# One joint sort of two token chunks for the last layer's experts

## The chip, the cores and the metric

The kernel runs on one core of one Trainium2 chip. The metric is the device time of one execution in microseconds. Three executions of the kernel before are known, and their median is the time that counts. The profile is of one further execution.

## The reference

2048 tokens of width 128 pass through four layers, each an attention-like part and a feed-forward part. The change is in the last feed-forward part, a mixture of eight experts of which each token uses two:

```python
    def _L3_ffn_ref(x, gate_w, w1, w3, w2):
        TOP_K = 2
        logits = jnp.einsum('btd,de->bte', x, gate_w)
        probs = jax.nn.softmax(logits, axis=-1)
        expert_weights, expert_indices = jax.lax.top_k(probs, TOP_K)
        expert_weights = expert_weights / expert_weights.sum(-1, keepdims=True)
        E = w1.shape[0]
        out = jnp.zeros_like(x)
        for i in range(E):
            wi = jnp.where(expert_indices == i, expert_weights, 0.0).sum(-1)
            h = jax.nn.silu(jnp.einsum('btd,df->btf', x, w1[i])) * jnp.einsum('btd,df->btf', x, w3[i])
            out = out + jnp.einsum('btf,fd->btd', h, w2[i]) * wi[..., None]
        return out
...
    h = _layernorm(x, axis=-1) * (1 + cb) + sb
    x = x + gb * _L3_ffn_ref(h, L3_ffn_gate_w, L3_ffn_w1, L3_ffn_w3, L3_ffn_w2)
```

The part ahead of it in the same layer holds a state-space recurrence along the sequence, with 16 states for each of 128 channels.

## The kernel before

The tokens are cut into four chunks of 512, and every engine's program is made of one strand per chunk (c = 0 to 3) and one for set-up; the string ORDER says, token by token, which engine issues the next piece of which strand, so work of different chunks and layers is interleaved in a fixed order. In the last experts each chunk of 512 tokens has 1024 (token, expert) pairs. They are sorted by expert and each expert's share is padded to whole tiles of 128 rows, which needs at most NJ = (1024 + 8 x 127) // 128 = 15 tiles per chunk, so all 15 are always computed: 60 for the kernel. GpSimd sends the normalised rows into a DRAM buffer by indirect DMA in sorted order (`send`), the sync queue reads them back tile by tile, and for each tile GpSimd fetches that expert's 768 KB of weights into a ring of four buffers (`fetch`). The results go to DRAM and come back by indirect DMA (chunk 3, the last one, builds its first eight tiles and returns its last seven by matrix products instead). Chunk c + 1's recurrence needs chunk c's last states, so chunks reach the last experts one after the other, and the tiles of an early chunk are interleaved with the earlier parts of the later ones.

Of the kernel before, what the change touches and what calls it, by code (L numbers as in the profile page):

```python
# [33 lines left out]
    "tyytyojkkkopopeppplfmaoomaflrrfoalmnqarfqnafnrqoaahsokaaqqkksekkkkfrsgskskkfieacofoeffhoaaaahokkeykaccfkkkaafhdkfckiaaio"  # L34
    "hockjajccfkkmaafjkbfmkamkgddofciogaaodokcfccimpmcmomchhmmbbmmkocgbmhmkccgchobmkbbppllblbbpllpblllgcoclhflcccllmmcghhcmcm"
    "bmhccgcohcmchmmhhcccmmcmocmtdmcncchmbbbnhmmgcggcchhhccmbhbbllmcclchcbhclclllbmddghbbnbgrggdmeabfpbblmpakaallnmfarrboffrb"
    "flrathlaallkkaffkafkdfkaanfaoogkkbbkbgkkggadfanddffnnnfanibfdillfaanabfbbkgdpkgbkkadkakdfbkiddlankidngakandnfnakqdikfcla"
    "ahaaalflddkqiiqidddnqnqdngdnandpdnaainnnbkagddfpdfiaaaaaffakfkaapkkdkdipdaiiidfdddnnfdnfdndfndnddikidkdndnnikdkdiikidkdd"
    "dniakinafdafafaaffadkdikddkikaaapafkaaffafafdfaaniafsaaanfpaaaaflnqqfnasksfsskibpkaakkgkgkakbbfpfbfbggbbllgbglbgllaagaaa"
    "agflllbblkfblbkbgkagkgkgkbpgbbkbaapgglqlbblagllllbblfblbbblfdlfbbbfggbglfbbiqkkblkkbbqbbbgkkgblgkkbbgqglalblflaqafafaafg"  # L40
    "agakgkkfagkcrkrlcclhkclpphhlchlpccpflcmlbhhmmpagbmfbmgmchahgakkahbffmmfmbbmmgaaffccffbkfclffckfchlchhcclhcgkkqbbbhlffbkh"
    "bbhmfrmgabmglcggmccgmchmchbmmmagmfmcahcccccffcmffhbbragccffamcfkkkfkfarhhaakfkkaahkffafakfkkafffkafkcccfcckkfkhcmhfmaarm"
    "famffakfcckkffkffmfarakckkkahakahhakbhbbbmqbbbbgmmgmgagbmkklkbbqllklkbmlllcqmgbbalfbbgbbggalgbklhlkcqclhkchlppbbhlplphfq"
    "cccbmmmmracccfggaghakkmagkckkkfkgakcckfflhlaklhhckklfclhlkaklhalfakkkbfkakfbfkbkgaggaakakakkkkkakkkakkkkkbkkkagbbkkkbkal"
    "kkkalklcckgkckkkckkkubbrucccccclhklhpphlcmphpqkqfqccrhpaqmcfmgmmaarmhamqccmhahkcccchkkfhammaakakamckfkkpccrmfkpmbfcpgkmg"
    "kamharafhpbhahlkfbphbkakgfagpmfbbmggpafmgampggbkagggallglffpkgbkggpagmfbgpllgkbgamfgpblgmbgmaglgcllglbbhclkchkkchgkcchll"
    "kbbgklbfblckgkbmgallgbmggcbflgalgllbkgmggbglbglhbllkgbggclgmbglsgdsllblmibddlimibnrrdlkribprdphllddlppnpdniirclilnbdngnh"
    "bicflddldlhicmqqmahncnfqnnqngdadkidkbiikddgdkdikbfikkchllhgbklgllbillilglbslllgngbnllglblllbkgbllbgnbnlnbblncnhnbkkhlblh"
    "llhmhhbllhllhlblhlhlllblmllbllmmmblllllcclhllclhlhlcllhcvvlhhcmhhammhlcchmqqahmhmmaqamfqfkcckhcgkkcmhqkchmmchkhhmbamgkah"
    "lmhmbbhdghmbildfbnldfbliclchlclhcmmchmhchhmdhmchmmchnbbmmcnbmclgblqdcigddimdqddmmmmandklpcbhsbkgkqcglddfmqmdmnrrlbiiarbr"  # L50
    "shkdddddlpicndlhlgcsiddqmgmihmhmcqmmbmhbmmdgmmmgqhnahqnakanaffnaksalafabkikpbikfalgqbliaafbkkipbkakgganqfnaaqlfapbmgmaqm"
    "mmcnkbkfaanflcmchlkclpnchkckfakampmhaalfakkafkcnpclnmdmcclgdlialmbkidgkcikpbpmmclppmfldlddimpmaimmdfmqqcnqnqqagmmmakkafn"
    "bnsfammgmambkfbllblfdddllfkgdlffkfllddlkillkbbgkgkbildliilldiklnaaiakabflplbbbkgadlgflbqlgbkbglbflqbblkbgbllgbqbkgfblglb"
    "flqablblblgbkkgbqbgbglalafblqfalagkbpbglabplkdgqaaillbfkqadkffakbfdflpakaiddpilddddiksilkqaqnfakdqffqkfgkpaanaddpkfsknaq"
    "kfadnffkffnpckipkaaiasanikfbkcfnfkgafbnipkbfmblpgmlbgmmamagmdlmgkbgmaliakggakfddldgddkffflfpldkpllkaasaanlddfkfkfnkdnnnb"
    "bbbkinbanfliapflibbpikgaqilkfplbggbbasglgngclqnnbqclbbnglglbkggalglqlbbqbngmbnmngmnllbglgldgkqldqimldlibidmgkbibbmlddkgd"
    "plpbmbgnbgbdplgpfqmmwwqganbfllagnlibblggdbnbglqkqgklkbflbgbngbgblglqlqkgnkbslsklsbgsbkikallgmgsdlgirqgldikrlrdkrnqhkdlkq"
# [12 lines left out]
    "chnnscnnccsndhcindrdimsmddminmdicnnccchndmmwdiciddmdidnccnnchndmdiddididncnncndsmmdiwddidisdnnnsndrdixxdididndnnxndssidd"  # L70
    "mssidmsndnsdniddiddmnsddnniddmsddnnidnddiddmnwidnnxdddnidnndsdddnndinddnddndidndndddidndnndddidndnddnnndnnnx"
# [109 lines left out]
def build(nc, x_d, cs_d, w3_d, pk, temps, out_d):  # L181
    from contextlib import ExitStack
    ctx = ExitStack()
    with ctx:
# [39 lines left out]
        edge = sb("edge", [128, 16])  # L224
# [26 lines left out]
        d_rows = [[sem(f"d_l{c}{j}") for j in range(4)] for c in range(NC)]  # L251
# [97 lines left out]
        def p2_vector(s, q, e):  # L349
# [39 lines left out]
            e.tensor_scalar(edge[:, :], V["iota"], 128.0, None, ALU.mult)  # L389
# [5 lines left out]
            e.tensor_scalar(slots[:, :], edge[:, :], V["pio"], None, ALU.add)  # L395
# [57 lines left out]
        def p0_sync(s, q, e):  # L453
# [20 lines left out]
            for c in range(NC):  # L474
                e.dma_start(sx[c].rearrange("(p n) d -> p n d", n=NJ), brow2[:, :].unsqueeze(1).broadcast_to([128, NJ, 128])).then_inc(d_blank[c], 16)
# [1585 lines left out]
        over = [min(4, NJ - 4 * k) for k in range(4)]  # L2061
        XT3, OUT3, Z3, U3 = (6, 7, 8, 9), (3, 4, 5, 6), (10, 1), (0, 2)
# [9 lines left out]
        home3 = (T[0][2], T[0][3])  # L2072
        ones3 = T[1][10][:, 0:128]

        def ring_slot(c, j):

            if c < LAST:
                n = c * NJ + j
# [3 lines left out]
            return 0, j % 4, (LAST * NJ - j % 4 + 3) // 4 + j // 8 + 1  # L2082
# [6 lines left out]
        def product3(c, j):  # L2089
            return T[1][8 + j % 2] if c == LAST else T[c][U3[j % 2]]  # L2090
# [4 lines left out]
        def l3f_tensor(s, q, e):  # L2095
# [563 lines left out]
```

## Time and profile before

| | before |
|---|---|
| device time, median of 3 (lowest to highest) | 1275.29 us (1269.32 to 1275.55) |
| device time of the profiled execution | 1260.86 us |
| span of the profiled execution | 1259.1 us |
| TensorE matmuls busy | 1128.0 us, 90% of the span |
| VectorE busy | 902.0 us, 72% |
| ScalarE busy | 697.0 us, 55% |
| GpSimd busy | 510.6 us, 41% |
| mean granted TensorE clock | 0.93 of full speed |
| DMA | 76.86 MB in 39838 packets |

A busy time is the time in which an engine had work in hand; the rest of the span it waited. PE is TensorE's matmuls, PEld its weight loads, DVE VectorE, ACT ScalarE, POOL GpSimd. The granted clock is a share of full speed. The shares are averages over stages that differ, so they are read stage by stage.

### The profile page before, as it was taken

Reading aid. Unit: us, or ns where it says so; the run is one execution under the profiler, and the core shown is the slowest. Engines: PE = TensorE matmul, PEld = TensorE weight load, DVE = VectorE, ACT = ScalarE, POOL = GpSimd, SP = SyncE. Lnnn points to the kernel's source line nnn. Section 1 sums busy time; section 2 is a strip of 40 time slices with the busy share of each in tenths; the row PEclk is TensorE's granted clock in tenths of the full one; section 3 lists DMA queues with packets and bytes.
Section 4 is the critical chain, followed back from the end, with each engine's and each line's share of the span. In section 5 each row is a group of like instructions: output and inputs, shape, how many; then the busy total and the mean of one; then the engine's idle time right before and its main releaser. Section 6 shows DMA issues by size and latency. Waiting matters only on the chain.

```text
span 1259.1 us, 15646 instructions
## 1 busy us (share of the span) xinstructions
PE 1128.0 (90%) x5494; PEld 714.2 (57%) x5494; DVE 902.0 (72%) x2074; ACT 697.0 (55%) x1167; POOL 510.6 (41%) x482
## 2 busy tenths in 40 slices
PE   7999999899999999999999776899998978639977
PEld 6765544355445574655544323597776746318967
DVE  4856437556658857779799998685688799956554
ACT  4575666876735755745676544653424777425221
POOL 2322123212225220065238455663276366584372
PEclk8999999999999879999999875898999989659999
DMA  8500000000000000000000000425323302046673
GB/s 266 194 1 1 1 1 0 1 1 1 1 17 1 1 1 1 18 1 1 1 1 1 0 0 17 149 87 180 126 82 101 109 16 97 16 127 217 236 254 118
DMA packets 39838, 76.86 MB, mean 61 GB/s; under 512 B 3281, under 2 KB 29009, under 8 KB 39249
## 3 DMA queue, kind: packets, MB, share of 16 engines
q0 software_dynamic: 10688, 51.39, 11.9%
q1 hardware_dynamic: 29072, 24.48, 6.1%
q8 instruction: 44, 0.72, 0.2%
q14 instruction: 34, 0.27, 0.1%
HBM read 65.30 MB, written 10.55 MB: 60 GB/s over the span
## 4 chain that ended last, share of the span: by engine, by line
PE 55%; DVE 13%; ACT 11%; POOL 10%; issue 6%; DMA 5%; POOLq 0%; SPq 0%; DVEq 0%; ACTq 0%
PE ps L894 7%; PE ps L2161 5%; PE ps L1469 4%; PE ps L2169 3%; PE ps L1278 2%; DVE own L2027 2%; PE ps L1287 2%; PE ps L668 2%; DMA g_f<-w,slot 2%; PE ps L856 2%; POOL sx L2414 2%; POOL own L2051 2%; PE ps L654 2%; POOL own L2446 1%; PE ps L1589 1%
## 5 line engine op out<-in xcount | busy, mean ns | idle before, releaser
L894 PE MATMUL ps<-own,g_f 128*128 128x512 f32 x320 | 146.1, 597 | 1.1 <-DVE own L1103 1.1
L1221 POOL TENSOR_TENSOR own<-own 128x512 f32<-128x512 f32 x32 | 43.4, 1355 | 162.4 <-PE ps L894 92.1
L894 PEld LDWEIGHTS ps<-own,g_f 128*128 128x128 f32 x320 | 59.1, 191 | 66.8 <-issue 58.4
L2027 DVE TENSOR_TENSOR_SCAN own<-own,carry 128x512 f32<-128x512 f32 x48 | 77.2, 1608 | 20.4 <-POOL own L2051 17.1
L2051 POOL TENSOR_TENSOR own<-own 128x512 f32<-128x512 f32 x32 | 51.9, 1622 | 77.6 <-ACT own L1977 77.6
L1931 PE MATMUL ps<-own,g_c 128*128 128x512 f32 x64 | 45.2, 795 | 40.7 <-POOL own L2057 40.5
L2238 ACT ACTIVATE own<-ps 128x512 f32<-128x512 f32 x60 | 35.7, 596 | 79.6 <-PE ps L2161 79.0
L1968 ACT ACTIVATE own<-own,Acol 128x512 f32<-128x512 f32 x64 | 45.2, 714 | 56.4 <-PE ps L1931 56.2
L2352 DVE TENSOR_TENSOR own<-ps,own 128x512 f32<-128x512 f32 x60 | 41.1, 684 | 47.1 <-PE ps L2161 40.2
L526 ACT ACTIVATE own<-xs,sm 128x128 f32<-128x128 f32 x128 | 52.5, 482 | 31.1 <-POOL sm L518 31.0
L1887 POOL TENSOR_TENSOR own<-own 128x512 f32<-128x512 f32 x32 | 43.6, 1365 | 55.4 <-DVE own L1861 51.7
L2161 PE MATMUL ps<-own,g_f 128*128 128x128 f32 x400 | 54.9, 289 | 5.7 <-DMA g_f<-w,slot 5.0
L1469 PE MATMUL ps<-g_l,own 128*128 128x512 f32 x128 | 59.9, 609 | 0.0
L2161 PEld LDWEIGHTS ps<-own,g_f 128*128 128x128 f32 x400 | 51.5, 203 | 12.7 <-DMA g_f<-w,slot 5.8
L2411 POOL DMA_INDIRECT early<-w,slot x27 | 29.0, 1074 | 71.1 <-PE ps L2169 54.7
L2161 PE MATMUL ps<-own,early 128*128 128x128 f32 x432 | 55.9, 279 | 2.0 <-DMA early<-w,slot 1.4
L2161 PEld LDWEIGHTS ps<-own,early 128*128 128x128 f32 x432 | 52.3, 194 | 5.0 <-DMA early<-w,slot 2.0
L1354 ACT ACTIVATE own<-ps 128x512 f32<-128x512 f32 x64 | 37.4, 585 | 31.8 <-PE ps L1271 28.4
L1713 POOL TENSOR_TENSOR own<-own 128x512 f32<-128x512 f32 x32 | 48.1, 1506 | 12.9 <-ACT carry L1619 12.5
L1388 DVE SCALAR_TENSOR_TENSOR own<-ps,own 128x512 f32<-128x512 f32 x64 | 42.8, 684 | 9.3 <-ACT own L1357 9.0
L2057 POOL TENSOR_TENSOR own<-own 128x512 f32<-128x512 f32 x32 | 47.7, 1492 | 3.3 <-DVE own L2031 3.3
L1103 DVE TENSOR_TENSOR own<-own 128x512 f32<-128x512 f32 x32 | 27.0, 842 | 30.7 <-PE ps L894 27.9
(480 smaller groups left out, 3095.3 us busy)
## 6 DMA issues: line engine op xcount, KB each, us to landing
sx<-brow SPq DMA_DIRECT2D x4, 960.0 KB, 10.4
so<-own SPq DMA_DIRECT2D x11, 256.0 KB, 5.0
own<-sx SPq DMA_DIRECT2D x10, 256.0 KB, 4.8
g_l<-p_l SPq DMA_DIRECT2D x1, 2449.0 KB, 13.6
g_f<-p_f SPq DMA_DIRECT2D x1, 2223.5 KB, 9.1
own<-cs SPq DMA_DIRECT2D x8, 256.0 KB, 3.0
g_l<-p_l SPq DMA_DIRECT2D x1, 1866.0 KB, 10.9
g_l<-t_wmod SPq DMA_DIRECT2D x1, 1152.0 KB, 10.3
```

Source lines behind the costliest of these rows:

```text
L526: m = e.activation(tl(T[c][0], i), xs[:, 4 * c + i, :], ACT.Identity, bias=nm[:, i:i + 1], scale=rs[:, i:i + 1])
L894: x = e.matmul(s.bank["V%d%d%d" % (it, k, cc)][:, :], ew2[:, m, 128 * cc:128 * cc + 128], gm, start=False, stop=m == 3)
L1221: e.tensor_tensor(R.gm[m % 2], R.g[m], R.mask[k][m], ALU.mult).then_inc(*s.pool.up("m%d%d%d" % (it, k, m)))
L1469: m = e.matmul(p[:, :], tl(T[c][6 + k], i), w21[:, k, 512 * half:512 * half + 512], start=k == 0, stop=k == 1)
L1713: e.tensor_tensor(st, st, T[c][6], ALU.mult).then_inc(*s.pool.up("q%d" % (n - 1)))
L1887: e.tensor_tensor(g, T[c][FU[m % 3]], T[c][FT[m % 2]], ALU.mult).then_inc(*s.pool.up("m%d" % m))
L1931: e.matmul(s.bank["Y"][:, :], V["ident"], T[c][AH[(2 * k) % 4]], start=k == 0, stop=k == 7).then_inc(*s.pe.up("Y%d" % k))
L1968: e.activation(T[c][AH[n % 4]], dt, ACT.Exp, scale=Acol[:, n:n + 1]).then_inc(*s.act.up("A%d" % n))
L2027: e.tensor_tensor_scan(H, A, H, init, ALU.mult, ALU.add).then_inc(*s.dve.up("H%d" % n))
L2051: e.tensor_tensor(b, b, T[c][6], ALU.mult).then_inc(*s.pool.up("B%d" % n))
L2057: e.tensor_tensor(a, a, T[c][AH[(2 * k + 1) % 4]], ALU.add).then_inc(*s.pool.up("sum%d" % k))
L2161: m = e.matmul(tl(p, f), tl(w, f), x, start=True, stop=True)
```

## The change

Chunks 0 and 1 are sorted together. Their 2048 pairs need at most (2048 + 8 x 127) // 128 = 23 tiles in place of 2 x 15 = 30, so the kernel computes 53 tiles in place of 60, and fetches weights 53 times. Strand 1 does the joint ranking, all 16 sends and the 23 tiles; strand 0 leaves after its own selection of experts and only collects and adds its rows at the end. No row is sent until both chunks' slots are known. The number of sends (8 per 512 tokens) and of returns stays. The tiles' rows, inputs and products of strand 1 use buffers of chunk 0 and chunk 1. Each indirect send or return of the joint pair is a piece of its own in the order, where eight followed each other in one piece. The whole ORDER string is another one, for all layers of the kernel and not only the last.

```diff
--- before.py
+++ after.py
@@ the interleaving list @@
 ORDER = (
...
 )
...
         slots = sb("slots", [128, 16])
-        smb = [sb(f"smb{c}", [128, 64], BF16) for c in range(NC)]
+        smb01 = sb("smb0", [128, 128], BF16)
+        smb = [smb01[:, 0:64], smb01[:, 64:128]] + [sb(f"smb{c}", [128, 64], BF16)[:, :] for c in (2, 3)]
+        where01 = sb("where01", [128, 24], U32)
         slot = [sb(f"slot{c}", [128, 24], U32) for c in range(NC)]
         decay = sb("decay_sb", [128, 1])
-        sx = [nc.dram_tensor(f"sx{c}", (NJ * 128, D), F32, kind="Internal").ap() for c in range(NC)]
-        so = [nc.dram_tensor(f"so{c}", (NJ * 128, D), F32, kind="Internal").ap() for c in range(NC)]
+        TILES = [0, (4 * W + 8 * 127) // 128, NJ, NJ]
+        sx = [None] + [nc.dram_tensor(f"sx{c}", (TILES[c] * 128, D), F32, kind="Internal").ap() for c in range(1, NC)]
+        so = [None] + [nc.dram_tensor(f"so{c}", (TILES[c] * 128, D), F32, kind="Internal").ap() for c in range(1, NC)]
         banks = Banks([ctx.enter_context(nc.psum_tensor(f"ps{i}", [128, W], F32)) for i in range(8)])
...
-        d_rows = [[sem(f"d_l{c}{j}") for j in range(4)] for c in range(NC)]
+        d_rows = [[sem(f"d_l{c}{j}") for j in range(6 if c == 1 else 4)] for c in range(NC)]
...
             q.wait_ge(*P.pool("zero"))
-            for c in range(NC):
-                e.dma_start(sx[c].rearrange("(p n) d -> p n d", n=NJ), brow2[:, :].unsqueeze(1).broadcast_to([128, NJ, 128])).then_inc(d_blank[c], 16)
+            for c in range(1, NC):
+                n = TILES[c]
+                e.dma_start(sx[c].rearrange("(p n) d -> p n d", n=n), brow2[:, :].unsqueeze(1).broadcast_to([128, n, 128])).then_inc(d_blank[c], 16)
...
-        over = [min(4, NJ - 4 * k) for k in range(4)]
-        XT3, OUT3, Z3, U3 = (6, 7, 8, 9), (3, 4, 5, 6), (10, 1), (0, 2)
+
+        over = [[min(4, n - 4 * k) for k in range((n + 3) // 4)] for n in TILES]
+        XT3, OUT3, Z3, U3 = ([None] + [[T[c][i] for i in homes] for c in range(1, NC)] for homes in ((6, 7, 8, 9), (3, 4, 5, 6), (10, 1), (0, 2)))
+        ROW3 = [None] + [[T[c][2 + k] for k in range(4)] for c in range(1, NC)]
+        GET3 = [[T[1][2], T[1][3]], [T[1][4], T[1][5]], [T[2][7], T[2][8]], [T[0][2], T[0][3]]]
+        XT3[1], OUT3[1], Z3[1], U3[1], ROW3[1] = T[1][2:8], T[0][2:8], T[0][8:10], [T[0][10], T[1][8]], T[0][2:8]
 
 
...
             if c < LAST:
-                n = c * NJ + j
+                n = j if c == 1 else TILES[1] + j
                 return 0, n % 4, n // 4 + 1
             if j % 8 < 4:
                 return 1, j % 4, j // 8 + 1
-            return 0, j % 4, (LAST * NJ - j % 4 + 3) // 4 + j // 8 + 1
+            return 0, j % 4, (TILES[1] + TILES[2] - j % 4 + 3) // 4 + j // 8 + 1
...
+            if c == 0:
+                return
             p = banks.take(s, q, "rank", (s.dve, "at"))
             q.wait_ge(*P.dve("route"))
+            if c == 1:
+                q.wait_ge(*ST[7][0].dve("ohb"))
             q.wait_ge(*s.dve("ohb"))
-            b = smb[c]
-            e.matmul(p[:, 0:64], trib[:, :], b[:, :], start=True, stop=False)
-            for k in range(1, 8):
-                e.matmul(p[:, 8 * k:64], oneb[:, 0:128], b[:, 0:64 - 8 * k], start=False, stop=k == 7)
-            for k in range(8):
-                m = e.matmul(p[:, 64:72], oneb[:, 0:128], b[:, 8 * k:8 * k + 8], start=k == 0, stop=k == 7)
+            b = smb01[:, :] if c == 1 else smb[c]
+            n = 128 if c == 1 else 64
+            e.matmul(p[:, 0:n], trib[:, :], b, start=True, stop=False)
+            for k in range(1, n // 8):
+                e.matmul(p[:, 8 * k:n], oneb[:, 0:128], b[:, 0:n - 8 * k], start=False, stop=8 * k + 8 == n)
+            for k in range(n // 8):
+                m = e.matmul(p[:, n:n + 8], oneb[:, 0:128], b[:, 8 * k:8 * k + 8], start=k == 0, stop=8 * k + 8 == n)
             m.then_inc(*s.pe.up("rank"))
...
+        def added3(s, q, e, w):
+            c = s.c
+            yield
+            q.wait_ge(d_back[c], 128)
+            for i in range(4):
+                xi = xs[:, 4 * c + i, :]
+                e.scalar_tensor_tensor(out=xi, in0=tl(GET3[c][0], i), scalar=w[:, 0, i:i + 1], in1=xi, op0=ALU.mult, op1=ALU.add).then_inc(*s.dve.up("f%d" % i))
+            for i in range(4):
+                xi = xs[:, 4 * c + i, :]
+                yield
+                q.wait_ge(*s.dve("f%d" % i))
+                e.scalar_tensor_tensor(out=xi, in0=tl(GET3[c][1], i), scalar=w[:, 1, i:i + 1], in1=xi, op0=ALU.mult, op1=ALU.add).then_inc(*s.dve.up("x" if i == 3 else "y%d" % i))
             yield
 
         def l3f_vector(s, q, e):
...
+            if c == 0:
+                yield from added3(s, q, e, w)
+                return
             p = s.bank["rank"]
-            more = z[:, 300:332].rearrange("p (e n) -> p e n", e=8)
-            rows, end, first = z[:, 332:340], z[:, 340:348], z[:, 348:356]
-            at = z[:, 364:428].rearrange("p (g n) -> p g n", g=8)
-            yield
+            n, groups = TILES[c], 16 if c == 1 else 8
+            most = 8 if c == 1 else 4
+            if c == 1:
+                zj, parts = T[1][9], [z[:, 160:224]]
+                over3, at = zj[:, 0:8 * n], zj[:, 192:320]
+                more, rows, end, first, slotf, which = zj[:, 320:384], zj[:, 384:392], zj[:, 392:400], zj[:, 400:408], zj[:, 408:424], zj[:, 424:424 + n]
+            else:
+                over3, at = z[:, 490:490 + 8 * n], z[:, 364:428]
+                more, rows, end, first, slotf, which = z[:, 300:332], z[:, 332:340], z[:, 340:348], z[:, 348:356], z[:, 356:364], z[:, 428:428 + n]
+            more = more.rearrange("p (e n) -> p e n", e=8)
+            over3 = over3.rearrange("p (j n) -> p j n", j=n)
+            at = at.rearrange("p (g n) -> p g n", n=8)
             q.wait_ge(*s.pe("rank"))
-            e.tensor_tensor(more, p[:, 64:72].unsqueeze(2).broadcast_to([128, 8, 4]), edge[:, 0:4].unsqueeze(1).broadcast_to([128, 8, 4]), ALU.is_gt).then_inc(*s.dve.up("more"))
+            e.tensor_tensor(more, p[:, 8 * groups:8 * groups + 8].unsqueeze(2).broadcast_to([128, 8, most]), edge[:, 0:most].unsqueeze(1).broadcast_to([128, 8, most]), ALU.is_gt).then_inc(*s.dve.up("more"))
             yield
...
             e.tensor_reduce(slotf, at, AX.X, ALU.add).then_inc(*s.dve.up("at2"))
             yield
             q.wait_ge(*s.dve.now())
-            e.tensor_scalar(slot[c][:, 8:8 + NJ], which, V["pio"], None, ALU.add).then_inc(*s.dve.up("where"))
-            e.tensor_copy(slot[c][:, 0:8], slotf).then_inc(*s.dve.up("slot"))
+            e.tensor_scalar(where01[:, 0:n] if c == 1 else slot[c][:, 8:8 + n], which, V["pio"], None, ALU.add).then_inc(*s.dve.up("where"))
+            if c == 1:
+                e.tensor_copy(slot[0][:, 0:8], slotf[:, 0:8])
+            e.tensor_copy(slot[c][:, 0:8], slotf[:, groups - 8:groups]).then_inc(*s.dve.up("slot"))
             at8 = z[:, 364:428].rearrange("p (j g) -> p j g", j=LATE)
-            slotk = slotf.rearrange("p (i k) -> p k i", k=2)
+            slotk = slotf[:, 0:8].rearrange("p (i k) -> p k i", k=2)
...
                     elif j == 0 and c < LAST:
-                        q.wait_ge(d_sent[c], 128)
+                        q.wait_ge(d_sent[c], 256 if c == 1 else 128)
                     elif j == 0:
...
+        def collected3(s, q, e):
+            c = s.c
+            f = max(c, 1)
+            q.wait_ge(d_out3[f], 32 if c == LAST else 16 * len(over[f]))
+            for i in range(4):
+                for k in range(2):
+                    if i or k:
+                        yield
+                    at = smu[c][:, 2 * i + k:2 * i + k + 1] if c == LAST else slot[c][:, 2 * i + k:2 * i + k + 1]
+                    e.indirect_dma_start(tl(GET3[c][k], i), None, so[f][0:128 * LATE] if c == LAST else so[f], bass.IndirectOffsetOnAxis(ap=at, axis=0)).then_inc(d_back[c], 16)
...
                 elif j >= 4:
-                    q.wait_ge(*ST[7][c - 1].pe("o%d" % (NJ - 1)))
-                elif c in (1, 2):
-                    q.wait_ge(*ST[7][c - 1].pe("o%d" % (NJ - 4 + j)))
+                    q.wait_ge(*ST[7][c - 1].pe("o%d" % (TILES[c - 1] - 1)))
+                elif c == 2:
+                    q.wait_ge(*ST[7][1].pe("o%d" % (TILES[1] - 4 + j)))
                 else:
                     for k in range(NC):
-                        q.wait_ge(*ST[5 if c else 1][k].dve("x"))
-                e.indirect_dma_start(ring3[lane][i], None, w3_d.rearrange("e p n -> (e p) n"), bass.IndirectOffsetOnAxis(ap=slot[c][:, 8 + j:9 + j], axis=0)).then_inc(d_ring[lane][i], 16)
-
-            def send(g):
-                e.indirect_dma_start(sx[c], bass.IndirectOffsetOnAxis(ap=slot[c][:, g:g + 1], axis=0), tl(T[c][0], g // 2), None).then_inc(d_sent[c], 16)
-
+                        q.wait_ge(*ST[5 if c == LAST else 1][k].dve("x"))
+                e.indirect_dma_start(ring3[lane][i], None, w3_d.rearrange("e p n -> (e p) n"), bass.IndirectOffsetOnAxis(ap=where01[:, j:j + 1] if c == 1 else slot[c][:, 8 + j:9 + j], axis=0)).then_inc(d_ring[lane][i], 16)
+
+            def send(b, g):
+                e.indirect_dma_start(sx[c], bass.IndirectOffsetOnAxis(ap=slot[b][:, g:g + 1], axis=0), tl(T[b][0], g // 2), None).then_inc(d_sent[c], 16)
+
+            if c == 0:
+                yield
+                q.wait_ge(*ST[7][1].dve("slot"))
+                yield from collected3(s, q, e)
+                yield
+                return
             q.wait_ge(d_blank[c], 16)
             q.wait_ge(*s.act("xn"))
             if c < LAST:
                 q.wait_ge(*s.dve("slot"))
-                for g in range(8):
-                    send(g)
+                if c == 1:
+                    q.wait_ge(*ST[7][0].act("xn"))
+                for b in ((0, 1) if c == 1 else (c,)):
+                    for g in range(8):
+                        if b != (0 if c == 1 else c) or g:
+                            yield
+                        send(b, g)
             yield
             q.wait_ge(*s.dve("where"))
             for j in range(3):
...
-                q.wait_ge(d_sent[c], 128)
-                if c == LAST and k == 3:
-                    q.wait_ge(*s.pe("X4"))
-                e.dma_start((later3[k - 2] if c == LAST else T[c][2 + k])[:, 0:128 * n].rearrange("p (j d) -> p j d", j=n),
-                            sx[c][512 * k:512 * k + 128 * n].rearrange("(j p) d -> p j d", p=128)).then_inc(d_rows[c][k], 16)
-            for j in range(NJ + 1):
-                if j and (j % 4 == 0 or j == NJ) and (c < LAST or j <= LATE):
-                    k = (j - 1) // 4
-                    n = over[k]
-                    yield
-                    q.wait_ge(*s.dve("o%d" % (j - 1)))
+            if c:
+                for k in range(2 if c == LAST else 0, len(over[c])):
+                    n = over[c][k]
+                    yield
+                    q.wait_ge(d_sent[c], 256 if c == 1 else 128)
+                    if c == LAST and k == 3:
+                        q.wait_ge(*s.pe("X4"))
+                    e.dma_start((later3[k - 2] if c == LAST else ROW3[c][k])[:, 0:128 * n].rearrange("p (j d) -> p j d", j=n),
+                                sx[c][512 * k:512 * k + 128 * n].rearrange("(j p) d -> p j d", p=128)).then_inc(d_rows[c][k], 16)
+                for k in range(2 if c == LAST else len(over[c])):
+                    n = over[c][k]
+                    yield
+                    q.wait_ge(*s.dve("o%d" % (4 * k + n - 1)))
                     e.dma_start(so[c][512 * k:512 * k + 128 * n].rearrange("(j p) d -> p j d", p=128),
-                                T[c][OUT3[k]][:, 0:128 * n].rearrange("p (j d) -> p j d", j=n)).then_inc(d_out3[c], 16)
+                                OUT3[c][k][:, 0:128 * n].rearrange("p (j d) -> p j d", j=n)).then_inc(d_out3[c], 16)
             yield
             q.wait_ge(*s.dve("x"))
             e.dma_start(ov[:, 4 * c:4 * c + 4, :], xrows(c)).then_inc(landed["out"], 16)
```

## Rows read from the trace of the kernel before

**Rows 1.** Busy time by stage: stretch, length, each engine's busy us, clock, DMA share, GB/s.

```profile
800.00:850.00 50.00, 44.80 (x352) 39.99 (x350) 34.90 (x80) 27.24 (x47) 30.22 (x30) 0.93 0.41 139
850.00:900.00 50.00, 47.10 (x256) 34.35 (x256) 30.66 (x110) 18.30 (x33) 12.85 (x16) 0.93 0.39 129
950.00:1000.00 50.00, 46.61 (x281) 34.73 (x280) 40.21 (x102) 29.72 (x47) 25.48 (x28) 1.00 0.29 97
1050.00:1100.00 50.00, 37.83 (x189) 22.80 (x189) 47.22 (x85) 29.30 (x55) 27.63 (x21) 0.82 0.14 43
```

**Rows 2.** Chain that ended last, chunk 0's tiles: start us, us, what.

```profile
825.10 0.99 PE ps L2169 x8
826.09 1.79 PE ps L2161 x16
```

**Rows 3.** Timeline of GpSimd: the first send of chunk 0, then of chunk 1.

```profile
790.07 1.24 POOL L2414 DMA_INDIRECT sx<-own,slot  x1 [2.37 <-DVE slot L2289]
835.27 1.04 POOL L2414 DMA_INDIRECT sx<-own,slot  x1 [0.16 <-issue]
```

More of the change, by code:

```diff
@@ L473, in p0_sync @@
             q.wait_ge(*P.pool("zero"))
-            for c in range(NC):
-                e.dma_start(sx[c].rearrange("(p n) d -> p n d", n=NJ), brow2[:, :].unsqueeze(1).broadcast_to([128, NJ, 128])).then_inc(d_blank[c], 16)
+            for c in range(1, NC):
+                n = TILES[c]
+                e.dma_start(sx[c].rearrange("(p n) d -> p n d", n=n), brow2[:, :].unsqueeze(1).broadcast_to([128, n, 128])).then_inc(d_blank[c], 16)
             yield
@@ L2115, in turned @@
                 q.wait_ge(d_rows[c][k], 16)
-                for i in range(over[k]):
-                    m = e.transpose(tl(p, i), tl(later3[k - 2] if c == LAST else T[c][2 + k], i), V["ident"])
+                for i in range(over[c][k]):
+                    m = e.transpose(tl(p, i), tl(later3[k - 2] if c == LAST else ROW3[c][k], i), V["ident"])
                 m.then_inc(*s.pe.up("XT%d" % k))
@@ L2138, in summed @@
                 for i in range(4):
-                    m = e.matmul(tl(p, i), tl(back3[j - LATE], i), tl(T[c][OUT3[j // 4]], j % 4), start=j == LATE and i == 0, stop=j == NJ - 1 and i == 3)
+                    m = e.matmul(tl(p, i), tl(back3[j - LATE], i), tl(OUT3[c][j // 4], j % 4), start=j == LATE and i == 0, stop=j == NJ - 1 and i == 3)
                 m.then_inc(*s.pe.up("Y%d" % j))
             if c < LAST:
-                for k in range(4):
+                for k in range(len(over[c])):
                     yield
@@ L2170, in down @@
                 m.then_inc(*s.pe.up("o%d" % j))
-            for j in range(NJ + 1):
+            for j in range(TILES[c] + 1):
                 if c == LAST:
@@ L2214, in l3f_scalar @@
             if c < LAST:
-                for k in range(4):
+                for k in range(len(over[c])):
                     yield
@@ L2221, in l3f_scalar @@
                     gathered(j)
-            for j in range(NJ + 1):
+            for j in range(TILES[c] + 1):
                 if c == LAST:
@@ L2271, in l3f_vector @@
             yield
-            over3 = z[:, 490:490 + 8 * NJ].rearrange("p (j n) -> p j n", j=NJ)
-            which = z[:, 428:428 + NJ]
-            slotf = z[:, 356:364]
             q.wait_ge(*s.dve.now())
-            e.tensor_tensor(over3, end.unsqueeze(1).broadcast_to([128, NJ, 8]), edge[:, 0:NJ].unsqueeze(2).broadcast_to([128, NJ, 8]), ALU.is_le).then_inc(*s.dve.up("over"))
-            e.tensor_tensor(at, p[:, 0:64].rearrange("p (g n) -> p g n", g=8), first.unsqueeze(1).broadcast_to([128, 8, 8]), ALU.add).then_inc(*s.dve.up("at"))
+            e.tensor_tensor(over3, end.unsqueeze(1).broadcast_to([128, n, 8]), edge[:, 0:n].unsqueeze(2).broadcast_to([128, n, 8]), ALU.is_le).then_inc(*s.dve.up("over"))
+            e.tensor_tensor(at, p[:, 0:8 * groups].rearrange("p (g n) -> p g n", n=8), first.unsqueeze(1).broadcast_to([128, groups, 8]), ALU.add).then_inc(*s.dve.up("at"))
             yield
@@ L2334, in l3f_vector @@
                 e.tensor_copy(smu[c][:, 0:8], clip).then_inc(*s.dve.up("clip"))
-            for j in range(NJ + 1):
+            for j in range(TILES[c] + 1):
                 if c == LAST and j == NJ - 1:
@@ L2340, in l3f_vector @@
                         xi = xs[:, 4 * c + i, :]
-                        e.scalar_tensor_tensor(out=xi, in0=tl(home3[0], i), scalar=near[:, 0, i:i + 1], in1=xi, op0=ALU.mult, op1=ALU.add).then_inc(*s.dve.up("f%d" % i))
-                if j < NJ:
+                        e.scalar_tensor_tensor(out=xi, in0=tl(GET3[c][0], i), scalar=near[:, 0, i:i + 1], in1=xi, op0=ALU.mult, op1=ALU.add).then_inc(*s.dve.up("f%d" % i))
+                if j < TILES[c]:
                     yield
@@ L2376, in l3f_vector @@
                     q.wait_ge(*s.dve("f%d" % i))
-                    e.scalar_tensor_tensor(out=xi, in0=tl(home3[1], i), scalar=near[:, 1, i:i + 1], in1=xi, op0=ALU.mult, op1=ALU.add).then_inc(*s.dve.up("y%d" % i))
+                    e.scalar_tensor_tensor(out=xi, in0=tl(GET3[c][1], i), scalar=near[:, 1, i:i + 1], in1=xi, op0=ALU.mult, op1=ALU.add).then_inc(*s.dve.up("y%d" % i))
                 yield
@@ L2430, in l3f_gpsimd @@
                     for g in range(2):
-                        send(2 * (j - 3) + g)
+                        send(c, 2 * (j - 3) + g)
                     yield
                     fetch(j)
-            for j in range(7 if c == LAST else 3, NJ):
+            for j in range(7 if c == LAST else 3, TILES[c]):
                 yield
@@ L2439, in l3f_gpsimd @@
                 q.wait_ge(*s.dve("clip"))
-                q.wait_ge(d_out3[c], 32)
-            else:
-                q.wait_ge(d_out3[c], 64)
-            for i in range(4):
-                for k in range(2):
-                    at = smu[c][:, 2 * i + k:2 * i + k + 1] if c == LAST else slot[c][:, 2 * i + k:2 * i + k + 1]
-                    e.indirect_dma_start(tl(home3[k] if c == LAST else T[c][7 + k], i), None, so[c][0:128 * LATE] if c == LAST else so[c], bass.IndirectOffsetOnAxis(ap=at, axis=0)).then_inc(d_back[c], 16)
+            yield from collected3(s, q, e)
             yield
```

129 lines of the change are left out of this document (62 added, 67 removed).

## The prediction

> TensorE bounds the kernel where the early tiles run: it is busy 44.8, 47.1 and 46.6 us in three stretches of 50 us between 800 and 1000 us. From 1050 to 1100 us it has only 37.8 us, while VectorE has 47.2 [rows 1]; there the recurrence of the late chunks sets the pace.
>
> The change takes away seven tiles. One tile costs TensorE 1.79 us for its two input products and 0.99 us for the output product [rows 2], 2.78 us in all, so seven free about 19.5 us, and their transposes perhaps 1 us more. With them go seven weight fetches, seven activations and fourteen VectorE evictions, all of them beside TensorE's path. The ranking matmuls stay about as many.
>
> Not all 20 us comes off the end. The tiles are filler between the recurrence's pieces; where VectorE has 47 of 50 us, taking out filler leaves TensorE idle for longer instead. I take the first two thirds of the tiles as lying in the TensorE-bound stretches, worth 13 us. The tail, chunks 2 and 3 with their 30 tiles, isn't shortened; it only starts earlier. Against that stands a later start: chunk 0 sent its rows at 790.1 us and chunk 1 at 835.3 us, and now both must wait for chunk 1 [rows 3]. TensorE had other chunks' work in those 45 us, so the hole should be small, 1 to 3 us. The other order of the whole kernel moves single waits either way by a few microseconds. The sum is 1275.3 - 13 + 2, about 1264 us.
>
> The strongest way to a slower kernel: the fillers missing from 790 to 835 us leave TensorE idle there for some 15 us, and the joint tiles, finished late, pile up before chunk 2's, so that the 20 us saved come out of idle time only; it would then end at about 1284 us.
>
> I forecast 1264 us, 1248 to 1279 us in 8 cases of 10. Chances: faster by over 0.5% 0.67, within 0.5% 0.19, slower by over 0.5% 0.14.

## The result, and the profile after

| | before | after |
|---|---|---|
| device time, median of 13 (lowest to highest) | 1271.84 us (1256.4 to 1275.55) | 1256.64 us (1249.99 to 1265.19) |
| ratio, 95% interval | | 0.9904 (0.9878 to 0.9929) |
| device time of the profiled execution | 1260.86 us | 1256.58 us |
| span of the profiled execution | 1259.1 us | 1254.5 us |
| matmuls busy | 1128.0 us | 1116.2 us |
| VectorE busy | 902.0 us | 895.9 us |
| GpSimd busy | 510.6 us | 501.5 us |
| mean granted TensorE clock | 0.93 | 0.921 |
| DMA | 76.86 MB | 69.94 MB |

The ratio is 12.2 us of 1271.84 (0.0096 x 1271.84; 9.0 to 15.5 us by its interval). The two profiled spans differ by only 4.6 us, because the profiled execution of before was one of its quick ones. So whole spans of single profiles are not subtracted below; stages of them are compared, and whole times only by the ratios.

The stretches that answer to [rows 1], in the changed kernel (columns as there):

```profile
800.00:850.00 50.00, 43.92 (x261) 39.18 (x260) 32.67 (x105) 23.78 (x46) 9.20 (x16) 0.65 0.00 1
850.00:900.00 50.00, 40.61 (x163) 23.63 (x162) 23.94 (x106) 16.32 (x27) 21.14 (x24) 0.84 0.37 125
950.00:1000.00 50.00, 47.23 (x308) 37.02 (x306) 36.87 (x93) 32.66 (x50) 21.24 (x24) 1.00 0.40 133
1050.00:1100.00 50.00, 27.63 (x94) 13.33 (x95) 43.16 (x90) 19.61 (x39) 40.05 (x35) 0.64 0.11 30
```

In the first row DMA is at 0.00 where before it was at 0.41: no tile of the last experts runs there yet. TensorE is nearly as busy as before, 43.9 us against 44.8, but with 261 matmul records in place of 352 and at a granted clock of 0.65 in place of 0.93. In the last row the joint tiles are through (VectorE writes the last one's result at 1053 us), and TensorE is busy for 27.6 us, at a clock of 0.64.

The joint tiles in the chain of waits, as [rows 2] (start us, us, what), and the first send in GpSimd's timeline, as [rows 3]:

```profile
942.68 1.79 PE ps L2174 x16
944.47 0.89 PE ps L2182 x8
```

```profile
850.26 1.24 POOL L2459 DMA_INDIRECT sx<-own,slot  x1 [5.07 <-DVE slot L2333]
```

A tile costs TensorE what it did, 2.7 to 2.8 us. The first send is 60 us later than chunk 0's was and 15 us later than chunk 1's.

Three VectorE additions that end a part for a chunk cut the trace into stages that mean the same in both orders: the end of chunk 1's recurrence (793.2 us before, 801.4 after), the end of chunk 3's third layer (1039.8, 1021.4), the end of chunk 3's recurrence (1149.2, 1141.5). Busy time by these stages, before:

```profile
793.20:1039.80 246.60, 225.57 (x1391) 171.41 (x1392) 186.90 (x427) 127.66 (x217) 131.02 (x123) 0.96 0.33 109
1039.80:1149.20 109.40, 74.10 (x392) 48.05 (x391) 87.29 (x151) 53.74 (x98) 72.50 (x60) 0.78 0.30 95
1149.20:1259.10 109.90, 93.58 (x780) 89.65 (x778) 57.91 (x178) 27.39 (x47) 48.59 (x51) 0.97 0.60 207
```

and after:

```profile
801.40:1021.40 220.00, 198.67 (x1120) 149.39 (x1120) 155.20 (x382) 103.99 (x178) 102.19 (x97) 0.88 0.24 79
1021.40:1141.50 120.10, 85.62 (x492) 59.73 (x491) 102.12 (x175) 63.69 (x112) 87.49 (x75) 0.82 0.39 130
1141.50:1254.50 113.00, 90.50 (x723) 86.24 (x721) 56.27 (x173) 26.11 (x45) 46.24 (x49) 0.92 0.54 183
```

The first stage is 26.6 us shorter. Part of that is only moved. Its start is 8.2 us later, with more work ahead of it (VectorE is busy for 582.3 us before it, in the kernel before for 569.9), and the next stage is 10.7 us longer: it now holds 100 more matmul records and 14.8 us more VectorE work. By the end of chunk 3's recurrence 7.7 us are left in this pair of profiles.

The later start doesn't come from the joint sort, as it is there already at the end of chunk 0's recurrence, ahead of any send or tile. Over all profiles of this document, one that mixes the two orders aside, that point lies at 732.6 to 745.1 us in the five with the old order and at 752.2 to 763.0 us in the four with the new one, and the end of chunk 1's recurrence at 781.8 to 793.8 and 800.5 to 811.3 us. On average the new order is some 16 us behind there. What the new order did in the first stage shows in one more time: chunk 2's attention part of the third layer ends at 841.0 us, before at 891.5. Its pieces now stand where chunk 0's tiles stood.

### The profile page after: what moved, and what is told of

It is laid out like the page before. It is cut to its first block, busy times and chain, and to the rows that moved or that the text cites. A ratio compares the mean times of both kernels' runs of the same rounds, so it can differ in the third digit from the quotient of the medians.

```text
span 1254.5 us, 15215 instructions
## 1 busy us (share of the span) xinstructions
PE 1116.2 (89%) x5319; PEld 702.5 (56%) x5319; DVE 895.9 (71%) x2050; ACT 697.9 (56%) x1164; POOL 501.5 (40%) x475
## 2 busy tenths in 40 slices
DMA packets 36059, 69.94 MB, mean 56 GB/s; under 512 B 3088, under 2 KB 26128, under 8 KB 35472
## 3 DMA queue, kind: packets, MB, share of 16 engines
q0 software_dynamic: 9680, 45.88, 10.7%
## 4 chain that ended last, share of the span: by engine, by line
PE 59%; DVE 12%; POOL 9%; ACT 9%; issue 6%; DMA 3%; another core or an unknown queue 2%; SPq 0%; DVEq 0%; ACTq 0%; POOLq 0%
PE ps L899 10%; PE ps L2174 5%; PE ps L1474 4%; PE ps L1283 3%; PE ps L2182 2%; PE ps L1292 2%; PE ps L673 2%; PE ps L659 2%; POOL own L2056 2%; PE ps L861 2%; PE ps L1276 1%; DVE own L2032 1%; PE ps L1307 1%; PE ps L969 1%
## 5 line engine op out<-in xcount | busy, mean ns | idle before, releaser
L899 PEld LDWEIGHTS ps<-own,g_f 128*128 128x128 f32 x320 | 61.2, 196 | 70.7 <-issue 62.9
L1226 POOL TENSOR_TENSOR own<-own 128x512 f32<-128x512 f32 x32 | 41.4, 1295 | 145.5 <-PE ps L899 90.0
L2032 DVE TENSOR_TENSOR_SCAN own<-own,carry 128x512 f32<-128x512 f32 x48 | 81.4, 1695 | 12.9 <-POOL own L2056 12.0
L514 POOL TENSOR_SCALAR sm<-sm 128x4 f32<-128x4 f32 x32 | 9.8, 307 | 168.6 <-DVE sm L506 167.6
L2396 DVE TENSOR_TENSOR own<-ps,own 128x512 f32<-128x512 f32 x53 | 36.2, 682 | 53.0 <-PE ps L2174 39.3
L1892 POOL TENSOR_TENSOR own<-own 128x512 f32<-128x512 f32 x32 | 46.9, 1468 | 64.0 <-DVE own L1866 45.8
L2056 POOL TENSOR_TENSOR own<-own 128x512 f32<-128x512 f32 x32 | 48.2, 1506 | 48.1 <-ACT own L1982 47.3
L2254 ACT ACTIVATE own<-ps 128x512 f32<-128x512 f32 x53 | 31.4, 596 | 61.9 <-PE ps L2174 51.1
L1718 POOL TENSOR_TENSOR own<-own 128x512 f32<-128x512 f32 x32 | 47.6, 1492 | 23.1 <-ACT carry L1624 23.1
L2174 PE MATMUL ps<-own,early 128*128 128x128 f32 x384 | 50.1, 280 | 3.9 <-DMA early<-w,where 2.9
L1359 ACT ACTIVATE own<-ps 128x512 f32<-128x512 f32 x64 | 37.5, 585 | 27.8 <-PE ps L1276 25.5
L2174 PEld LDWEIGHTS ps<-own,early 128*128 128x128 f32 x384 | 47.4, 195 | 9.1 <-issue 3.9
L2062 POOL TENSOR_TENSOR own<-own 128x512 f32<-128x512 f32 x32 | 45.7, 1431 | 4.7 <-DVE own L2036 4.6
L1668 DVE TENSOR_TENSOR_SCAN own<-decay_sb,carry,own 128x512 f32<-128x512 f32 x24 | 42.8, 1787 | 5.6 <-POOL own L1712 5.4
L1594 PEld LDWEIGHTS ps<-g_c,own 128*128 128x128 f32 x256 | 34.1, 201 | 22.5 <-POOL own L1718 15.3
## 6 DMA issues: line engine op xcount, KB each, us to landing
sx<-brow SPq DMA_DIRECT2D x2, 960.0 KB, 12.5
```

The source lines that it names most:

```text
L899: x = e.matmul(s.bank["V%d%d%d" % (it, k, cc)][:, :], ew2[:, m, 128 * cc:128 * cc + 128], gm, start=False, stop=m == 3)
L1668: e.tensor_tensor_scan(kv, decay.broadcast_to([128, W]), kv, init, ALU.mult, ALU.add).then_inc(*s.dve.up("scan%d" % n))
L1718: e.tensor_tensor(st, st, T[c][6], ALU.mult).then_inc(*s.pool.up("q%d" % (n - 1)))
L1892: e.tensor_tensor(g, T[c][FU[m % 3]], T[c][FT[m % 2]], ALU.mult).then_inc(*s.pool.up("m%d" % m))
L2032: e.tensor_tensor_scan(H, A, H, init, ALU.mult, ALU.add).then_inc(*s.dve.up("H%d" % n))
L2056: e.tensor_tensor(b, b, T[c][6], ALU.mult).then_inc(*s.pool.up("B%d" % n))
```

## The experiments

Eight kernels were run; each has its ratio against the kernel before on the same chip. The last column is the stage from the end of chunk 3's recurrence to the end of the kernel, called the tail.

| kernel | ratio (95% interval) | chunk 1's recurrence to chunk 3's third layer | to chunk 3's recurrence | tail |
|---|---|---|---|---|
| before | 1 | 246.6 | 109.4 | 109.9 |
| after | 0.9904 (0.9878 to 0.9929) | 220.0 | 120.1 | 113.0 |
| b_chunk0 | 0.9978 (0.9939 to 1.0016) | 245.3 | 108.4 | 116.9 |
| b_chunk1 | 0.9985 (0.9948 to 1.0023) | 249.9 | 109.0 | 120.4 |
| e_quarter | 0.9962 (0.9925 to 1.0) | 245.0 | 107.0 | 120.6 |
| a_twice | 1.0003 (0.9959 to 1.0047) | 227.4 | 121.6 | 110.7 |
| c_prefix | 0.9958 (0.9913 to 1.0003) | 220.3 | 120.4 | 110.8 |
| d_returns | 0.9887 (0.9828 to 0.9947) | 221.8 | 118.2 | 109.5 |
| g_early_returns | 0.9936 (0.9897 to 0.9976) | 221.0 | 119.6 | 115.1 |
| h_late_returns | 0.9972 (0.9937 to 1.0008) | 250.3 | 111.2 | 116.9 |

### b_chunk0 and b_chunk1: seven tiles fewer in the old order

```diff
-                if j < NJ:
+                if j < TILES[c]:
                     yield
                     yield from up(j)
+                elif j < NJ:
+                    yield
+                    yield
+                    yield
```

TILES is (8, 15, 15, 15) or (15, 8, 15, 15). The fetch, the activation and the two VectorE operations of a tile are left out in the same way.

> The kernel before, with its own order and its separate sorts, but tiles 8 to 14 of chunk 0 left out entirely (weights fetch, products, activation, evictions; their rows come back stale, so the output lacks them); their pieces in the order are empty. Theory (the seven tiles' TensorE time in a stretch that TensorE bounds is the gain): 12 to 19 us faster than before, at least as much as the change's 12. Rival (the gain comes from the other order of the whole kernel): 0 to 4 us faster.

> The same with tiles 8 to 14 of chunk 1 left out in place of chunk 0's; they lie where the trace shows VectorE at 47 of 50 us and TensorE waiting for the recurrence. Theory (a tile is worth its TensorE time only where TensorE bounds): 2 to 8 us faster, clearly less than with chunk 0's tiles left out. Rival (seven tiles are worth the same anywhere): the same as with chunk 0's, within 3 us. If the other order alone makes the gain: 0 to 4 us.

Measured: ratios 0.9978 and 0.9985, that is 2.8 and 1.9 us, and alike wherever the tiles lay. The expectation of 12 to 19 us missed, and so did "clearly less" for chunk 1's tiles; both numbers lie where the rivals had them, at 0 to 4 us and alike. The place of b_chunk0's missing tiles shows why. From the end of chunk 2's attention part of the third layer to that of chunk 3 it is 81.7 us before (891.5 to 973.2) and 82.2 us in b_chunk0 (886.1 to 968.3). The first half of that, before and then b_chunk0 (the second halves are alike, with 222 and 224 matmul records):

```profile
891.50:932.00 40.50, 39.10 (x244) 29.69 (x242) 29.57 (x82) 18.57 (x34) 20.80 (x22) 1.00 0.44 145
```

```profile
886.10:927.00 40.90, 31.59 (x111) 19.35 (x110) 26.50 (x73) 14.44 (x28) 18.74 (x20) 0.79 0.30 101
```

133 of 244 matmul records are gone, and nothing behind them comes earlier. TensorE idles more (31.6 us busy in place of 39.1), and what it still does takes longer, at a clock of 0.79 in place of 1.00. Its longest waits in b_chunk0's window are for other engines (us in total, times, longest):

```profile
PE ps L541 <- ACT own L526: 4.6, 2, 4.2
PE ps L1589 <- POOL own L1713: 3.9, 1, 3.9
```

In the kernel before it waited for 1.4 us in all in its window. These are ScalarE and GpSimd pieces of the late chunks' own work, for which the tiles' matmuls had filled the time. The weight fetches of the seven tiles are gone too in this run, so it wasn't they that set the pace.

### e_quarter: less TensorE time where it shows no idle time

```diff
-                    for f in range(4):
+                    for f in range(1 if c == 0 and j < 9 else 4):
```

in both input products, and the same in the output product.

> The kernel before with only one of the four column blocks computed in each product of chunk 0's first nine tiles (three quarters of their matmuls left out), everything else kept, so 9 x 2.78 x 0.75 = 18.8 us of TensorE time are gone between about 810 and 890 us, where TensorE is busy 25.9 of 25.9 us in one stretch. Theory (in the old order the tiles fill time that the attention-like work of the late chunks leaves over anyway, as leaving out later tiles suggests): the stretch from the end of chunk 1's recurrence to the end of chunk 2's attention part of the third layer, 98.3 us before, gets less than 5 us shorter, and the time stays within 0.4%. Rival (a tile is worth its TensorE time where TensorE shows no idle time): that stretch gets 10 us or more shorter and the kernel 8 us or more faster.

From the end of chunk 1's recurrence to the end of chunk 2's attention part of the third layer, before:

```profile
793.20:819.00 25.80, 20.60 (x123) 16.27 (x127) 15.99 (x41) 14.68 (x27) 16.72 (x18) 0.87 0.51 178
819.00:848.90 29.90, 29.90 (x260) 26.99 (x253) 23.84 (x53) 18.11 (x30) 18.70 (x18) 1.00 0.25 83
848.90:891.50 42.60, 39.70 (x223) 29.87 (x223) 24.84 (x83) 13.36 (x25) 11.20 (x13) 0.92 0.45 145
```

and e_quarter, cut at the same distances from the stage's start:

```profile
787.80:813.60 25.80, 20.02 (x103) 14.42 (x99) 16.45 (x42) 14.57 (x27) 18.02 (x19) 0.80 0.52 177
813.60:843.50 29.90, 25.47 (x174) 20.51 (x170) 19.91 (x46) 16.91 (x28) 16.33 (x17) 0.84 0.22 75
843.50:885.50 42.00, 36.40 (x165) 25.45 (x166) 26.43 (x90) 14.17 (x27) 12.09 (x13) 0.83 0.46 150
```

The stage went from 98.3 to 97.7 us with 162 of 600 matmul records gone. In two other profiles of the old order, with nothing left out by then, it took 100.1 and 100.2 us, so it may be up to 2.5 us shorter. In the middle window, where the matmuls had been busy for 29.9 of 29.9 us, there are 86 records less, and the clock is at 0.84 in place of 1.00. The theory of the expectation held: in the old order these tiles fill time that is there anyway. The whole time, 0.9962, is 4.8 us less (0 to 9.5 by its interval), so a few microseconds of gain are not excluded.

### a_twice: TensorE time given back in the new order

```diff
-                    for f in range(4):
+                    for f in (0, 1, 2, 3) * (2 if c == 1 and j % 3 == 2 else 1):
                         m = e.matmul(tl(p, f), tl(w, f), x, start=True, stop=True)
```

and the same in the output product.

> The changed kernel, with the matmuls of seven of its 23 joint tiles (every third) issued twice, so that TensorE has its 19.5 us back and nothing else. Theory (TensorE time of the tiles): the gain is given back in most part, 8 to 16 us slower than the changed kernel, so within 0.4% of before. Rival (weight traffic, GpSimd or VectorE work of the seven tiles, or the order, makes the gain): at most 4 us slower than the changed kernel, so still some 9 us faster than before.

Measured 1.0003, so by the medians the whole gain is gone: 12.6 us against the changed kernel (1.0003 / 0.9904; some 6 to 19 us by both intervals), for 22.8 us more of matmul time (1139.0 against 1116.2 us busy). Its three stages, as above:

```profile
807.10:1034.50 227.40, 209.60 (x1236) 161.78 (x1236) 155.84 (x383) 103.90 (x177) 102.51 (x97) 0.89 0.23 77
1034.50:1156.10 121.60, 90.06 (x545) 65.04 (x544) 101.56 (x174) 64.54 (x113) 88.75 (x75) 0.83 0.40 128
1156.10:1266.80 110.70, 90.16 (x724) 85.64 (x722) 56.26 (x173) 25.99 (x45) 46.60 (x49) 0.92 0.56 187
```

The first is 7.4 us longer than in the changed kernel, at the same VectorE, ScalarE and GpSimd work. That is beyond the spread: in the four other profiles of the new order this stage took 220.0 to 221.8 us. The next stage is 1.5 us longer. The start is 5.7 us later too, with the same instructions ahead of it, which is the spread between executions. So of TensorE's time, unlike in the old order, a good part is paid here, 8 to 9 us by these two stages.

### c_prefix: the old order for the first 785 us

The first 2790 tokens of ORDER are those of before, the rest those of after without the pieces already issued.

> The changed kernel, in the order of before for every piece up to the first piece of the last experts (about the first 785 us), then the new order. Theory (the gain lies in the joint sort): within 4 us of the changed kernel, so 8 to 16 us faster than before. Rival (the re-searched order of the earlier layers makes the gain): 8 us or more slower than the changed kernel, so within 4 us of before.

Measured 0.9958, between the two theories: 7 us slower than the changed kernel, with intervals that overlap. The trace has a reason that is in neither. The stages after chunk 1's recurrence are those of the changed kernel (220.3, 120.4, 110.8 us), but that recurrence ends at 814.3 us, 70.6 us after chunk 0's; in the changed kernel the two are 46.7 us apart, before 49.2. So the old order is ahead at the end of chunk 0's recurrence (743.7 us against 754.7) and loses it again up to chunk 1's; probably, where the two orders are joined, other chunks are less far on than the rest of the order assumes. So this run says that the later stages do not need the new early order; it does not measure what the early order brings by itself.

### d_returns: sixteen returns taken off GpSimd

```diff
+                if c == 1:
+                    q.wait_ge(d_out3[c], 16 * len(over[c]))
+                    for b in range(2):
+                        for k in range(2):
+                            at = 1024 * b + 512 * k
+                            e.dma_start(tile4(GET3[b][k]), so[c][at:at + 512].rearrange("(j p) d -> p j d", p=128)).then_inc(d_back[b], 16)
```

> The changed kernel with the 16 indirect returns of chunks 0 and 1 taken off GpSimd (four plain DMAs on the sync queue bring rows of the right amount but not each token's own), everything else kept. In the changed kernel these 16 single returns, about 20 us of GpSimd, lie between 1056 and 1090 us among the recurrence pieces that GpSimd computes for chunks 2 and 3, and the stage from the end of chunk 3's third layer to the end of its recurrence takes 120.1 us there against 109.4 us before. Theory (the returns are in the way of the recurrence and take back part of the gain): that stage gets 5 to 11 us shorter, the kernel 4 to 10 us faster than the changed one. Rival (the stage is longer because its VectorE work now meets more of the tiles', or for want of TensorE's clock): at most 2 us shorter.

The stage went from 120.1 to 118.2 us and the ratio from 0.9904 to 0.9887, inside each other's intervals. So the late returns are not what lengthens that stage by 10.7 us; the rival's number, at most 2 us, held.

### g_early_returns and h_late_returns: the order of fetches and returns in the tail

GpSimd's timeline in the tail of the kernel before, the middle six of eight returns left out:

```profile
1203.31 0.99 POOL L2411 DMA_INDIRECT g_f<-w,slot  x1 [0.30 <-issue]
1204.60 0.96 POOL L2446 DMA_INDIRECT own<-so,slot  x1 [0.30 <-issue]
...
1213.66 0.94 POOL L2446 DMA_INDIRECT own<-so,slot  x1 [0.30 <-issue]
1214.91 0.94 POOL L2411 DMA_INDIRECT g_f<-w,slot  x1 [0.30 <-issue]
```

and after, with three of the fetches left out:

```profile
1198.52 0.98 POOL L2456 DMA_INDIRECT g_f<-w,slot  x1 [0.30 <-issue]
1199.81 0.96 POOL L2456 DMA_INDIRECT g_f<-w,slot  x1 [0.30 <-issue]
...
1206.47 0.94 POOL L2456 DMA_INDIRECT g_l<-w,slot  x1 [1.97 <-remote]
1207.71 1.09 POOL L2439 DMA_INDIRECT own<-so,slot  x1 [0.30 <-issue]
```

Before, eight returns of chunk 2 held the next weight fetch back by 10.3 us; after, five fetches go first. In g_early_returns the changed kernel has the returns first again:

```diff
-L2456 DMA g_f<-w,slot 128x1536 x2
+L2456 DMA g_f<-w,slot 128x1536
+L2439 DMA own<-so,slot 128x128 x8
+L2456 DMA g_f<-w,slot 128x1536
 L2456 DMA g_l<-w,slot 128x1536 x4
```

(GpSimd's instructions; the later returns are gone from their places.) h_late_returns is the kernel before with the opposite edit, and with chunk 2's additions and store later.

> The changed kernel with one thing put back: the eight indirect returns of chunk 2 stand together again, ahead of five weight fetches of chunk 3, as in the kernel before. Theory (the single pieces let GpSimd issue chunk 3's weight fetches before the returns, and this shortens the tail): the tail from the end of chunk 3's recurrence to the end, 109.5 to 113.0 us in four profiles with the new order, grows to 115 to 121 us, and the kernel is 4 to 9 us slower than the changed one, about 0.996 of before. Rival (the tail differs by chance of when transfers land; the gain is all made before the tail): tail and time within 2 us of the changed kernel, 0.990 of before.

> The kernel before, 60 tiles and separate sorts, with that one thing of the change alone: the returns of chunk 2 are single pieces and follow the five weight fetches of chunk 3, and the additions and the store that use them stand later as well. Theory: the tail, 109.9 to 120.6 us in four profiles with the old order, is 108 to 113 us, and the kernel is 4 to 9 us faster than before (0.993 to 0.997). Rival: within 2 us of before.

Putting the returns first in the changed kernel: 0.9936, which is 4.1 us slower than it (0.0032 x 1271), tail 115.1 us against 109.5 to 113.0 in the four other profiles with the new tail. That is at the low end of the theory, and its interval overlaps the changed kernel's. The change alone in the kernel before: 0.9972, 3.6 us, but the tail was 116.9 us, not the 108 to 113 expected. So the order of fetches is worth about 4 us in both directions by the medians, and neither run shows it beyond its uncertainty.

The traces show it more clearly, at the last matmuls by which chunk 3 gathers a tile's input. After, g_early_returns, e_quarter (old order) and h_late_returns, with TensorE's wait ahead of them in brackets:

```profile
1207.60 2.05 PE L2137 MATMUL ps<-own 128*128 128x128 f32 x8 [6.62 <-DVE own L2342]
1223.26 2.05 PE L2137 MATMUL ps<-own 128*128 128x128 f32 x8 [11.73 <-issue]
1218.75 2.05 PE L2124 MATMUL ps<-own 128*128 128x128 f32 x8 [14.43 <-issue]
1224.31 1.13 PE L2124 MATMUL ps<-own 128*128 128x128 f32 x8 [4.20 <-issue]
```

With the returns late it is 5.9 to 6.6 us in the four profiles of the new order and 4.2 us in the old one; with the returns first it is 11.7 us in the new order and 11.0, 12.6 and 14.4 us in three profiles of the old. The exception is the profile of the kernel before, whose last wait there is 1.4 us; in it TensorE waits 5.2 us at another matmul instead, behind a VectorE that had waited 7.4 us for the returned rows. That the returns ahead of the fetches cost some 5 us at this place is so borne out by nine of the ten profiles; what is awaited there isn't named, and h_late_returns, which has the short wait, gains nothing in its tail as a whole.

## Why the prediction was right or wrong

The forecast was 11 us faster, from 1275.3 to 1264 us, with a range of 1248 to 1279. The kernel went to 1256.64 us from 1271.84, by the ratio 12.2 us (9.0 to 15.5). The size came out; the way to it did not, so that the two agree is in part luck.

**The main cause.** The gain is the seven tiles' TensorE time, and only together with an order that lets other work take its place. With the matmuls of seven tiles issued twice in the changed kernel, and nothing else changed, the ratio to before was 1.0003 (0.9959 to 1.0047): the whole 12.2 us were gone. In the trace of that run 8 to 9 us of it show as longer stages between fixed points of the program; the rest is within the spread of when they start. With seven tiles left out altogether but the old order kept, the ratio was 0.9978 or 0.9985, so 2 to 3 us, and at most 0.6% by the intervals (0.9939, 0.9948). Neither half makes the gain alone. Not tried was the new order with all 30 separate tiles; the run with doubled matmuls stands for its TensorE time only. Nor is it known how much of the new order is needed: with the old order kept for the first 785 us the ratio was 0.9958 (0.9913 to 1.0003).

**"Seven tiles free 19.5 us of TensorE time": right.** A tile took 1.79 + 0.89 us in the changed kernel; before it had been priced at 1.79 + 0.99, from a row of which the same trace has others at 0.89, so 18.8 us may be nearer. Matmul busy time fell by only 11.8 us in the whole, with the mean granted clock at 0.921 against 0.93.

**"Two thirds of the tiles lie where TensorE bounds, worth 13 us": this is the step that failed.** It took a busy share of 44.8 to 47.1 of 50 us for a bound. In one stretch of the kernel before, the matmuls were busy for 29.9 of 29.9 us. With three quarters of the matmuls of chunk 0's first nine tiles left out, the stage around it, between two fixed points of the program, went only from 98.3 to 97.7 us (100.1 and 100.2 us in two other profiles with all matmuls of that stage), and the kernel by 4.8 us (0 to 9.5). The tiles there are filler: they stand in the order between pieces of chunks 2 and 3 that wait for their own chain through the other engines, and TensorE is busy because they fill the gap. With seven whole tiles left out, TensorE waited 4.6 us for ScalarE and 3.9 us for GpSimd in a stretch of 41 us in which it had waited 1.4 us in all. Each engine issues in a fixed order, so a piece from further back cannot step into the gap. The Trainium skill (Perfetto Trace Analysis, Identifying the Most-Contended Engine) says to judge TensorE's headroom by the share of peak matmul work and by the weight loads' busy share rather than the matmuls', and then to optimise the most contended engine first. Here the weight loads were busy for 26.99 of 29.9 us in that stretch, 90%, and for 73.1 of 98.3 us in the stage, 74% and more than VectorE, and less TensorE work still hardly shortened the stage; the measurement decides, and neither busy share told the bound.

**"The later start leaves a hole of 1 to 3 us": the wrong picture.** The order was not the old one with a hole. The pieces of chunk 2's third layer moved to where chunk 0's tiles had been, so its attention part ended at 841.0 us in place of 891.5, and the tiles came later, beside work that needs filler. From the end of chunk 1's recurrence to the end of chunk 3's third layer the time fell from 246.6 to 220.0 us. This had a price that the forecast did not have, and it is paid ahead of any tile: in four profiles of the new order chunk 0's recurrence ended at 752.2 to 763.0 us and chunk 1's at 800.5 to 811.3, in five of the old at 732.6 to 745.1 and 781.8 to 793.8, so some 16 us later on average. And with fewer matmuls in the stretch from 800 to 850 us the granted clock was 0.65 against 0.93.

**"In the recurrence stage filler is worth little": right, and more was given back there.** The stage from the end of chunk 3's third layer to the end of its recurrence got 10.7 us longer, 120.1 against 109.4 us. It has 14.8 us more VectorE work in it (102.1 against 87.3 us), so part of the first stage's gain is work moved here. That the 16 single returns of chunks 0 and 1 on GpSimd were in the way was tested and fell: with them taken off GpSimd the stage was 118.2 us, so at most 2 us are theirs.

**"The tail isn't shortened": probably wrong, and not settled.** Four profiles with the old order of the tail had 109.9, 116.9, 120.4 and 120.6 us from the end of chunk 3's recurrence to the end, mean 117.0; four with the new order had 109.5 to 113.0, mean 111.0. The change lets GpSimd issue five weight fetches of chunk 3 ahead of chunk 2's eight returns, where before the returns delayed a fetch by 10.3 us. Undoing only that cost 4.1 us by the medians (0.9936 against 0.9904), doing only that in the kernel before brought 3.6 us (0.9972), both within their intervals of nothing; and with it done alone the tail was 116.9 us, not shorter than the old ones' mean. One wait of TensorE speaks for it: ahead of the last matmuls by which chunk 3 gathers a tile's input it stood still for 11.7 us with the returns first, against 5.9 to 6.6 us in the four profiles with the new order of the tail, and for 11.0 to 14.4 us in three profiles of the old order, though not in the kernel before's own. So some 4 us of the 12 may be this. Where the rest shows is not settled by when chunk 3's recurrence ended, 1141.5 us against 1149.2: with tile work left out in the old order it ended at 1139.8 to 1143.6 us as well, in three runs whose whole times gained 1.9 to 4.8 us, and identical code reaches the end of chunk 0's recurrence up to 12.5 us apart.

**The rival of a slower kernel** had TensorE idle for want of filler from 790 to 835 us. The waste did come, as clock and not as idle time (matmuls busy 43.9 of 50 us at 0.65), but other chunks' pieces had been put there. Its 1284 us looks like 1264 + 20, but the forecast had counted only 13 of the 20 us as gained: with none of them gained and 15 us more idle time the sum would be 1275.3 + 15, about 1290 us.

## What to carry to other kernels

In a program whose engines issue in a fixed interleaving, an engine that is busy 100% of a stretch may be busy with filler; before pricing a removal by busy time, leave a few of those instructions out in the old order and see whether the stretch gets shorter. If it doesn't, the saving is real only after the order is made anew, and the order has to pull forward the chain that the filler was hiding. A removal and its new order are one change: test each alone, as either may show nothing. And it may pay (some 4 us here, not shown beyond the uncertainty) to keep long runs of small transfers on a queue as single pieces, so that a large fetch can go ahead of them.

## What the runs showed of the hardware

Leaving out matmuls lowered the clock for those that stayed. With three quarters of nine tiles' matmuls gone, a window of 29.9 us that had run at 1.00, the level of 2.4 GHz throughout, ran at a mean of 0.84, so in part at 1.2 GHz, and its busy time fell from 29.9 to only 25.5 us for a third fewer records (260 to 174). At the 2.68 us that a tile's 24 records took elsewhere, the 86 that are gone would have been 9.6 us (an estimate), and 4.4 came off. With whole tiles left out, a stretch at 1.00 went to 0.79. A part of the saving on filler was eaten in this way.

The Trainium skill (TensorE: Matmul & The Clock Gate, Part 1) says that the clock gate sets its ratio by how busy the array has been recently. These two stretches agree: 39.1 us busy of 40.5 ran at 1.00, 31.6 of 40.9 at 0.79. But the busy share of a long stretch does not tell the clock by itself: in the kernel before 36.7 us busy of 41.2 ran at 1.00, and in the changed kernel 43.9 of 50, nearly the same share, at 0.65.

The spread between executions of the same code was wider than the effects sought: the end of chunk 0's recurrence lay between 732.6 and 745.1 us in five profiles in which nothing ahead of it differed, and the tail of the kernel before was 109.9 us in one profile and 120.6 us in another whose tail has the same instructions. In the second, TensorE stood still for 14.4 us at one place of the tail; two more profiles with the same order of the tail have 11.0 and 12.6 us there. What it waited for there the profile doesn't name, and it is left open.
